# Interleaving the step sizes, the running sums and the feature transposes with the rotation loop

## The chip, the core and the metric

The kernel runs on one core of a Trainium2 chip. A core has TensorE (PE, matrix products and transposes), VectorE (DVE), ScalarE (ACT), GpSimd (POOL) and SyncE (SP, which issues the DMAs). Each takes its own instructions in order; semaphores tie them together. The metric is the device time of one execution in microseconds.

## What is computed

A decoder block on 16 sequences of 128 tokens with 128 channels: a state-space layer with rotated keys and queries, a retention-like cross attention and a quantised feed-forward layer, each with a layer norm before it and a residual sum behind it. The change touches the preparation of the state-space layer only:

```python
z, v, B_raw, C_raw, dd_dt, dd_A, trap_logits, angle_logits = [proj[..., offs[i]:offs[i + 1]] for i in range(8)]
Bm = _state_rmsnorm(B_raw, B_norm_w)[:, :, None, :] + B_bias[None, None]
Cm = _state_rmsnorm(C_raw, C_norm_w)[:, :, None, :] + C_bias[None, None]
dt = jax.nn.softplus(dd_dt + dt_bias[None, None])
A = jnp.minimum(-jax.nn.softplus(dd_A), -A_FLOOR)
trap = jax.nn.sigmoid(trap_logits)
phase = jnp.cumsum(angle_logits, axis=1)[:, :, None, :]
Bm = _apply_rotary_pairs(Bm, phase)
Cm = _apply_rotary_pairs(Cm, phase)
alpha = jnp.exp(A * dt)
beta = (1.0 - trap) * dt * alpha
gamma = trap * dt
```

The recurrence over time that follows is computed as products within a unit of 128 tokens, weighted by the exponential of differences of running sums of A * dt.

## The kernel before

A unit is one sequence; there are B = 16, in four quads of four. The order of work on each engine is the order in which the code is written; no scheduler changes it. `link(ins)` lets an instruction of DVE raise the semaphore `small` and makes the next one wait for it. The PSUM banks are named by hand, `bank[0]` to `bank[7]`.

The stretch that matters runs from 28 to 70 us:

- **Projection.** `project` puts each unit's keys, queries, step logits and angles into `bcs`. ACT sums their squares (L486, L488) and takes the root for all units, `bcstd` (L505).
- **Phases.** PE sums the angles over time (L1175, `ang_psum`). DVE reduces them to within pi in six instructions of 512 columns (L821 to L826, `pr_ready`), and ACT makes sines (L515, `sin_ready`) and cosines (L517, `cos_ready`) in `feat`.
- **Step sizes.** DVE computes softplus of 8 values per token and unit (`sp`, 128 columns): L829 to L833, a series of seven linked terms at L835 (k = 15, 13, ..., 3), L837 to L840. Then the products `sg` (L844 to L850), `w_out` scaled (L852), the sums of the absolute values of `w1` and `w2` (L857, L858), the mean of w_v (L863, L864).
- **Running sums.** PE makes them from `sg` (L1186, L1189). DVE splits them into three bf16 parts, `cumb` (L868 to L873), and makes `cval` (L876, L877). L879 is the reciprocal `bcr` of `bcstd`. PE turns `feat` (L1183, 16 transposes in banks 4 to 7) and `cumb` (L1193, 16 transposes in banks 2 and 3); ACT copies both out (L521, L525).
- **Rotation loop**, 16 steps, one a unit. DVE (`norm_bc`): two scalings by `bcr` (L886), the dot product of key and query (L891), the product with the sines (L897); after every quad a copy of four dot products (L902). POOL (`rotate`): the product with the cosines (L315), a difference (L320) and a sum (L322). PE (`project_and_turn`): the product with `w_big` (L1203) and two transposes of the rotated unit (L1213, L1214); at unit 13 also `bias_products(0)` (L1224) and `decay_exponents(0)` (L1231 to L1236). ACT (`turned`): two copies of the product (L532, and L533 with Silu), one of the transposes (L535). `bcn` has four buffers, so DVE waits for the transposes of the unit four back; the banks of PE have two.
- **Loop over units** behind it. It begins with DVE's `rotated_channels(0)` (L945, after PE's bias products), POOL's `constant_channels(0)` (L334), seven small instructions that end in `dcoef` (L954 to L960), PE's `keep_awake` (L1148, five products that are used by nobody) and `gram(0)` (L1252), ACT's first decay (L557) and DVE's first weights (L975).

## Time and profile before

| | us |
|---|---|
| median of three runs (286.46 to 287.44) | 287.34 |
| the profiled execution | 287.98 |
| its span in the profile | 286.2 |
| DVE busy | 241.2 |
| PE busy | 221.0 |
| POOL busy | 173.3 |
| ACT busy | 156.0 |

A row of the instructions in order of time has start and length in us, engine, line of the kernel, operation, what it writes and reads, shapes, and a count where several were merged; in brackets stands how long the engine had been idle and what ended that. The length of a small instruction includes fixed time at both ends, so two that are not linked overlap, and what one costs is read from start to start.

### The profile page before, as it was taken

The page shows a single profiled execution, that of the slowest core. Times are in us where ns is not written, and L with a number is a line of the kernel's source. Part 1 is how long each engine was busy: PE and PEld are TensorE (multiplying, and loading weights), DVE is VectorE, ACT ScalarE, POOL GpSimd, SP SyncE. Part 2 cuts the span into 40 slices and gives each one's busy share as a digit, 9 for nine tenths or more (in the row PEclk, how much of TensorE's full clock was granted, in tenths as well). Part 3 has the DMA queues.
Part 4 walks back from the last instruction along what each step waited for, and adds up shares of the span by engine and source line. Part 5 has one row for each costly group of instructions (what it writes and reads, how often), then busy time and mean ns, then how long its engine had stood idle before and what let it go on. Part 6 is the DMA issues. An engine that isn't in the chain of part 4 may idle for free.

```text
span 286.2 us, 4584 instructions
## 1 busy us (share of the span) xinstructions
PE 221.0 (77%) x1291; PEld 157.6 (55%) x1299; DVE 241.2 (84%) x598; ACT 156.0 (55%) x373; POOL 173.3 (61%) x232
## 2 busy tenths in 40 slices
PE   0587158998999999999749998699868668587562
PEld 0444054555999998988416654565645234254351
DVE  4488899998777999998868999989996897888953
ACT  1278646876355633544331436073138987679764
POOL 7040006997887888894699757389988259701110
PEclk9999867999999999999979999799979999689867
DMA  7581000000000000000000000000000000010011
GB/s 199 154 227 38 0 2 0 0 2 2 0 2 1 2 0 1 2 0 13 19 9 15 16 18 18 0 11 0 1 0 0 2 0 0 2 34 25 18 37 39
DMA packets 10864, 6.53 MB, mean 23 GB/s; under 512 B 2236, under 2 KB 10198, under 8 KB 10840
## 3 DMA queue, kind: packets, MB, share of 16 engines
q1 hardware_dynamic: 10840, 6.24, 7.8%
q8 instruction: 11, 0.18, 0.2%
q14 instruction: 13, 0.11, 0.1%
HBM read 5.19 MB, written 1.05 MB: 22 GB/s over the span
## 4 chain that ended last, share of the span: by engine, by line
PE 38%; DVE 34%; issue 14%; ACT 5%; POOL 5%; SPq 2%; DMA 1%; DVEq 0%; POOLq 0%; ACTq 0%
PE bank L1252 5%; PE bank L1265 5%; DVE zv L1020 5%; PE bank L1224 5%; PE bank L1165 3%; DVE bcn L886 2%; PE bank L1322 2%; PE bank L1331 2%; PE bank L1234 2%; DVE rotT L1078 2%; DVE hm L1087 2%; DVE zv L1026 1%; DVE zv L913 1%; DVE pjunk L891 1%; DMA nwx<-in_nw_row_dram 1%
## 5 line engine op out<-in xcount | busy, mean ns | idle before, releaser
L404 POOL TENSOR_TENSOR zv<-zv 128x512 f32<-128x512 f32 x32 | 38.6, 1228 | 10.7 <-DVE zv L917 10.6
L1322 PE MATMUL bank<-zv,upper 128*128 128x512 f32 x64 | 31.9, 621 | 5.3 <-POOL zv L404 5.3
L334 POOL TENSOR_TENSOR kq<-rotT,hb_col 64x1024 f32<-64x1024 f32 x16 | 30.4, 1902 | 4.4 <-DVE dcoef L960 1.8
L1020 DVE TENSOR_TENSOR zv<-bank,zv 128x512 f32<-128x512 f32 x32 | 20.7, 682 | 5.1 <-PE bank L1322 5.0
L1331 PEld LDWEIGHTS bank<-ident,zv 128*128 128x128 f32 x128 | 18.0, 209 | 11.8 <-DVE zv L1026 8.0
L945 DVE TENSOR_TENSOR kq<-bank,rotT 64x512 f32<-64x512 f32 x32 | 22.0, 686 | 1.9 <-PE bank L1224 1.4
L557 ACT ACTIVATE dec<-bank 128x512 f32<-128x512 f32 x16 | 9.6, 597 | 25.1 <-PE bank L1236 25.1
L609 ACT ACTIVATE zv<-bank 128x128 f32<-128x128 f32 x16 | 4.4, 275 | 33.1 <-issue 18.9
L441 POOL TENSOR_SCALAR hdq<-hm,wsc 128x1 f32<-128x1 f32 x16 | 4.6, 290 | 28.7 <-DVE hm L1090 28.7
L315 POOL TENSOR_TENSOR rt<-bcn,feat 128x128 f32<-128x128 f32 x16 | 7.5, 471 | 23.6 <-DVE dotq L891 23.6
L1331 PE MATMUL bank<-ident,zv 128*128 128x128 f32 x128 | 19.0, 296 | 3.4 <-DVE zv L1026 3.4
L1322 PEld LDWEIGHTS bank<-zv,upper 128*128 128x128 f32 x64 | 12.4, 197 | 16.3 <-POOL zv L404 8.9
L1026 DVE TENSOR_TENSOR zv<-zv 128x512 f32<-128x512 f32 x16 | 20.3, 1267 | 0.6
L1383 PE MATMUL bank<-vc,w 128*128 128x512 f32 x32 | 18.2, 663 | 2.0 <-DVE rotT L1080 1.2
L1252 PE MATMUL bank<-kq 128*128 128x128 f32 x128 | 17.5, 280 | 2.3 <-DVE kq L945 1.3
L1203 PE MATMUL bank<-w_big,rotT 128*128 128x512 f32 x32 | 17.7, 635 | 0.5 <-ACT zv L533 0.5
L1252 PEld LDWEIGHTS bank<-kq 128*128 128x128 f32 x128 | 15.6, 191 | 3.7 <-DVE kq L945 2.0
L1224 PE MATMUL bank<-featT,mb 128*128 128x128 f32 x128 | 16.9, 275 | 0.0
L1265 PE MATMUL bank<-vc,wgt 128*128 128x128 f32 x128 | 16.9, 275 | 0.0
L1265 PEld LDWEIGHTS bank<-vc,wgt 128*128 128x128 f32 x128 | 16.6, 192 | 0.4
L655 ACT ACTIVATE kq<-bank,eps,hr 128x512 f32<-128x512 f32 x16 | 12.5, 781 | 6.8 <-DVE hr L1092 6.5
L1224 PEld LDWEIGHTS bank<-featT,mb 128*128 128x128 f32 x128 | 15.6, 192 | 0.0
(249 smaller groups left out, 671.0 us busy)
## 6 DMA issues: line engine op xcount, KB each, us to landing
x<-in_x_dram SPq DMA_DIRECT2D x4, 256.0 KB, 3.7
hbs_row<-in_ctxT_dram SPq DMA_DIRECT2D x16, 64.0 KB, 1.9
out_dram<-xo SPq DMA_DIRECT2D x8, 128.0 KB, 1.8
w<-in_w_dram SPq DMA_DIRECT2D x2, 256.0 KB, 3.0
hb_row<-in_hb_row_dram SPq DMA_DIRECT2D x1, 260.0 KB
hbs_row<-in_hbs_row_dram SPq DMA_DIRECT2D x1, 260.0 KB
w_big<-in_w_big_dram SPq DMA_DIRECT2D x1, 256.0 KB
w_q<-in_w_q_dram SPq DMA_DIRECT2D x1, 256.0 KB, 2.9
```

The costliest lines, as they stand in the source:

```text
L334: gp.tensor_tensor(kq[rows, :, n % 2, :].rearrange("p (k h) s -> p k h s", k=2), rotT[rows, :, n, :].unsqueeze(2).broadcast_to([D - 2 * RO ...
L404: gp.tensor_tensor(outer[:, n % 2, half_, :].rearrange("p r (h e) -> p r h e", e=XE), keys[:, half_].unsqueeze(3).broadcast_to([128, XE // ...
L945: ve.tensor_tensor(kq[rows, i::2, n % 2, :].rearrange("p (k j) s -> p k j s", k=2), bank[0][side, :].rearrange("p (k j s) -> p k j s", k=2 ...
L1020: ve.tensor_tensor(prod[:, half_, :].rearrange("p r (h e) -> p r h e", e=XE), bank[4 + 2 * (n % 2) + i][:, :].rearrange("p (r h e) -> p r ...
L1026: ve.tensor_tensor(part[:, n % 2], prod[:, 0:XE // 2, :], prod[:, XE // 2:XE, :], ALU.add)\
L1203: pe.matmul(bank[4 + b % 2][:, :], xnT_all[:, n, :], w_big[:, :], start=True, stop=True)\
L1224: mm = pe.matmul(bank[0][:, i * S:i * S + S], mb[:, 2 * i:2 * i + 2, :].rearrange("p i d -> p (i d)"), featT_[:, n, :], start=True, stop=True)
L1252: mm = pe.matmul(bank[2 + n % 2][:, h * S:h * S + S], kq[:, h, n % 2, :], kq[:, H + h, n % 2, :], start=True, stop=True)
L1265: mm = pe.matmul(bank[4 + n % 2][:, h * S:h * S + S], wgt[:, n % 2, h, :], vc[:, n, pair], start=True, stop=True)
L1322: pe.matmul(bank[4 + 2 * (n % 2) + i][:, :], upper[:, :], half_.rearrange("p r d -> p (r d)"), start=True, stop=True).then_inc(s["csum_psu ...
L1331: mm = pe.matmul(bank[1][:, b * S:b * S + S], part[:, n % 2, r, :], ident[:, :], start=(r == 0), stop=(r == XE // 2 - 1))
L1383: pe.matmul(bank[2 + m % 3][:, :], w1[:, c * 128:c * 128 + 128], xdT[:, QUAD * g:QUAD * g + QUAD, :].rearrange("p b s -> p (b s)"), start= ...
```

## The change

The rotation loop is begun as soon as the phases are done. What stood between is dealt out to its steps:

- DVE: the sum over `w1` and the reciprocal `bcr` move ahead of the phases. The softplus chain from k = 15 on, the `sg` products, `w_out`, the splitting of the running sums, `cval`, the sum over `w2` and the two of w_v are spread over the steps 0 to 14, behind the sine product of each. `chain` raises `small` without waiting, and `chained` waits for it where the value is read.
- PE: the products with `w_big` run one unit ahead; the first two stand before the loop. The feature transposes follow in the steps 1 to 4, the running sums' products in step 7, their transposes in step 12, the bias products and the first decay exponents in step 14, between the transposes of units 14 and 15. The product for the weight scales stands behind the loop.
- ACT: a quad of features is copied behind the units 2 to 5, the running sums behind unit 13.
- Features and running sums use banks 6 and 7; before they used 4 to 7, and 2 and 3.

```diff
+            ve.wait_ge(s["w2_loaded"], W2)
+            ve.tensor_reduce(wab[:, 0:1], w1[...], AX.X, ALU.add, apply_absolute_value=True).then_inc(s["w_abs"], 1)
+            ve.wait_ge(s["bc_std"], 1)
+            link(ve.reciprocal(bcr[...], bcstd[...]))
...
+            def series(k):
+                chained()
+                chain(ve.scalar_tensor_tensor(out=sp[3][...], in0=sp[3][...], scalar=1.0 / k, in1=sp[6][...],
+                                              op0=ALU.add, op1=ALU.mult))
+            def step_sizes(n):
+                if n < 3:
+                    series(15 - 4 * n)
+                    series(13 - 4 * n)
+                if n == 3:
+                    series(3)
...
+            def step_sums(n):
+                if n == 8:
+                    ve.wait_ge(s["cum_psum"], 1)
+                    link(ve.tensor_copy(cum[...], bank[0][:, 0:B * H].rearrange("p (n h) -> p n h", h=H)))
+                    chain(ve.tensor_copy(cumb[:, :, 0, :], cum[...]))
...
@@ in norm_bc, behind the product with the sines
+                    step_sizes(n)
+                    step_sums(n)
+                    weight_sums(n)
...
+            big_product(0)
+            big_product(1)
+            for n in range(B):
+                if 1 <= n < B - 1:
+                    big_product(n + 1)
+                rotated_turned(n)
+                if 1 <= n <= NQ:
+                    features_turned(n - 1)
+                if n == 7:
+                    running_steps()
+                if n == 12:
+                    running_turned()
+                if n == B - 2:
+                    pe.wait_ge(s["mb_ready"], 1)
+                    pe.wait_ge(s["c_ready"], 1)
+                    bias_products(0)
+                    pe.wait_ge(s["cumT_ready"], 2)
+                    decay_exponents(0)
...
+            for n in range(B):
+                turned(n)
+                if 2 <= n <= NQ + 1:
+                    features_kept(n - 2)
+                if n == 13:
+                    running_kept()
```

On DVE, from the end of the phases on, the rows before were (`sp` and `sg` are the step sizes, `bcn` the normed keys and queries, `pjunk,dotq` their dot product, `rt` the product with the sines):

```order
L833 TENSOR_SCALAR sp<-sp 128x128
L835 SCALAR_TENSOR_TENSOR sp<-sp 128x128 x7
L837 SCALAR_TENSOR_TENSOR sp<-sp 128x128
L839 TENSOR_SCALAR sp<-sp 128x128
L840 SCALAR_TENSOR_TENSOR sp<-sp 128x128
```

and at the same place of the changed kernel stand:

```order
L854 TENSOR_SCALAR sp<-sp 128x128
L931 TENSOR_SCALAR bcn<-bcs,bcr 128x128 x2
L936 ISA pjunk,dotq<-bcn 128x128
L936 ISA dotq 128x1
L942 TENSOR_TENSOR rt<-bcn,feat 128x128
L860 SCALAR_TENSOR_TENSOR sp<-sp 128x128 x2
```

The seven terms are now pairs, each behind the sine product of a step, and the first step follows the phases and five instructions of the chain directly.

On PE, at the end of the loop, before, from unit 13 on (`bcn` is the rotated unit, `featT,mb` the bias products, the three after them the decay exponents):

```order
L1213 MATMUL bank<-ident,bcn 128x128
L1214 MATMUL bank<-ident,bcn 128x128
L1224 MATMUL bank<-featT,mb 128x128 x4
L1231 MATMUL bank<-negb,identb 128x512
L1234 MATMUL bank<-cumT,selb 128x128 x4
L1236 MATMUL bank<-nindb,cumT 128x512
L1203 MATMUL bank<-w_big,rotT 128x512
```

and in the changed kernel, from unit 14 on:

```order
L1267 MATMUL bank<-ident,bcn 128x128
L1268 MATMUL bank<-ident,bcn 128x128
L1274 MATMUL bank<-featT,mb 128x128 x4
L1281 MATMUL bank<-negb,identb 128x512
L1284 MATMUL bank<-cumT,selb 128x128 x4
L1286 MATMUL bank<-nindb,cumT 128x512
L1267 MATMUL bank<-ident,bcn 128x128
L1268 MATMUL bank<-ident,bcn 128x128
L1308 MATMUL bank<-wab,ones 128x2
```

No product with `w_big` stands behind the decay exponents any more, but they stand one unit later, with only the last unit's transposes behind them.

## Rows read from the trace of the kernel before

**Rows 1.** The page: the span.
```profile
span 286.2 us, 4584 instructions
```

**Rows 2.** The chain that ended last, in order of time: start, us, what.
```profile
28.63 1.11 PE bank L1175 x2
...
60.03 0.47 POOL rt L315
```

**Rows 3.** DVE in order of time, 28 to 44 us; columns as above.
```profile
28.59 0.29 DVE L813 TENSOR_TENSOR sp<-bcs,dtb 128x128 f32<-128x128 f32 x1
29.77 0.69 DVE L821 TENSOR_SCALAR kq<-bank 128x512 f32<-128x512 f32 x1 [0.88 <-PE bank L1175]
...
35.62 2.25 DVE L835 SCALAR_TENSOR_TENSOR sp<-sp 128x128 f32<-128x128 f32 x7
37.91 0.29 DVE L837 SCALAR_TENSOR_TENSOR sp<-sp 128x128 f32<-128x128 f32 x1
38.23 0.23 DVE L839 TENSOR_SCALAR sp<-sp 128x128 f32<-128x128 f32 x1
...
39.41 0.23 DVE L849 TENSOR_TENSOR sg<-sg,sp 128x64 f32<-128x64 f32 x1
39.56 0.22 DVE L850 TENSOR_TENSOR sg<-sg,sp 128x64 f32<-128x64 f32 x1
39.81 0.48 DVE L852 TENSOR_SCALAR w_out<-w_out,onw 128x128 f32<-128x128 f32 x2
40.21 0.68 DVE L857 TENSOR_REDUCE wab<-w 128x1 f32<-128x512 f32 x1
40.80 0.67 DVE L858 TENSOR_REDUCE wab<-w 128x1 f32<-128x512 f32 x1
...
42.39 0.23 DVE L870 TENSOR_TENSOR cumr<-cum,cumb 128x64 f32<-128x64 f32 x1
42.65 0.20 DVE L871 CAST cumb<-cumr 128x64 bf16<-128x64 f32 x1
...
43.65 0.34 DVE L879 RECIPROCAL bcr<-bcstd 128x32 f32<-128x32 f32 x1
44.03 0.48 DVE L886 TENSOR_SCALAR bcn<-bcs,bcr 128x128 f32<-128x128 f32 x2
```

**Rows 4.** DVE, the rotation loop and the start of what follows it.
```profile
44.76 0.29 DVE L897 TENSOR_TENSOR rt<-bcn,feat 128x128 f32<-128x128 f32 x1
44.97 0.70 DVE L886 TENSOR_SCALAR bcn<-bcs,bcr 128x128 f32<-128x128 f32 x2
...
46.24 0.63 DVE L886 TENSOR_SCALAR bcn<-bcs,bcr 128x128 f32<-128x128 f32 x2
...
47.12 0.40 DVE L897 TENSOR_TENSOR rt<-bcn,feat 128x128 f32<-128x128 f32 x1
47.44 0.63 DVE L886 TENSOR_SCALAR bcn<-bcs,bcr 128x128 f32<-128x128 f32 x2
...
63.44 0.40 DVE L897 TENSOR_TENSOR rt<-bcn,feat 128x128 f32<-128x128 f32 x1
63.76 0.42 DVE L902 COPY dot<-dotq 128x4 f32<-128x4 f32 x1
64.10 1.40 DVE L945 TENSOR_TENSOR kq<-bank,rotT 64x512 f32<-64x512 f32 x2
65.42 1.53 DVE L954 TENSOR_TENSOR sg<-bcs,bcr 128x64 f32<-128x64 f32 x1
66.99 0.23 DVE L955 TENSOR_TENSOR sg<-bcs,bcr 128x64 f32<-128x64 f32 x1
...
69.44 0.69 DVE L975 TENSOR_TENSOR wgt<-bank,dec 128x512 f32<-128x512 f32 x1 [0.93 <-ACT dec L557]
```

**Rows 5.** ACT in order of time.
```profile
29.18 0.32 ACT L505 ACTIVATE bcstd<-ssq,eps 128x32 f32<-128x32 f32 x1
...
35.53 0.64 ACT L515 ACTIVATE feat<-kq 128x512 f32<-128x512 f32 x1
36.07 0.71 ACT L517 ACTIVATE feat<-kq,eps 128x512 f32<-128x512 f32 x1
38.04 0.59 ACT L521 ACTIVATE featT<-bank 65x512 f32<-65x512 f32 x1 [1.26 <-PE bank L1183]
...
44.04 1.92 ACT L525 ACTIVATE cumT<-bank 12x1024 bf16<-12x1024 bf16 x2 [2.91 <-PE bank L1193]
...
66.49 0.38 ACT L532 ACTIVATE zv<-bank 128x256 f32<-128x256 f32 x1
...
67.04 0.39 ACT L535 ACTIVATE rotT<-bank 128x256 f32<-128x256 f32 x1
67.45 1.28 ACT L557 ACT_TABLE_LOAD   x1
68.74 0.60 ACT L557 ACTIVATE dec<-bank 128x512 f32<-128x512 f32 x1
```

**Rows 6.** POOL in order of time: steps 0 and 15, and what follows.
```profile
44.93 0.46 POOL L315 TENSOR_TENSOR rt<-bcn,feat 128x128 f32<-128x128 f32 x1 [22.88 <-DVE dotq L891]
45.47 0.38 POOL L320 TENSOR_TENSOR bcn<-rt 128x64 f32<-128x64 f32 x1
45.80 0.36 POOL L322 TENSOR_TENSOR bcn<-rt 128x64 f32<-128x64 f32 x1
...
64.52 0.32 POOL L322 TENSOR_TENSOR bcn<-rt 128x64 f32<-128x64 f32 x1
64.98 1.90 POOL L334 TENSOR_TENSOR kq<-rotT,hb_col 64x1024 f32<-64x1024 f32 x1
```

**Rows 7.** PE in order of time.
```profile
40.30 0.52 PE L1186 MATMUL bank<-sg,upper 128*128 128x64 f32 x2
...
62.81 1.06 PE L1224 MATMUL bank<-featT,mb 128*128 128x128 f32 x8
...
71.50 1.16 PE L1252 MATMUL bank<-kq 128*128 128x128 f32 x8 [1.28 <-DVE kq L945]
```

**Rows 8.** Busy time by stretch, PE: stretch, us, PE busy (x), clock, DMA share, GB/s.
```profile
27.10:30.50 3.40, 1.97 (x6) 1.00 0.00 0
...
33.90:37.30 3.40, 0.47 (x2) 0.50 0.00 0
37.30:40.70 3.40, 3.40 (x19) 0.50 0.02 5
```

More of the change, by code:

```diff
@@ L518, in _, with features_kept @@
             act.wait_ge(s["pad_set"], 5)
[L519 removed]
+            def features_kept(i):
                 act.wait_ge(s["featT_psum"], i + 1)
                 act.activation(featT[:, QUAD * i:QUAD * i + QUAD, :].rearrange("p n s -> p (n s)"),
[L522 to L526 removed]
@@ L528, in turned @@
-            def turned(g, first, last):
-                for b in range(QUAD):
-                    n = QUAD * g + b
-                    act.wait_ge(s["big_psum"], n + 1)
-                    act.activation(zv[:, n, DI:2 * DI], bank[4 + b % 2][:, DI:2 * DI], ACT.Copy)
-                    act.activation(sz[:, n, :], bank[4 + b % 2][:, 0:DI], ACT.Silu).then_inc(s["zv_ready"], 1)
-                    act.wait_ge(s["rotT_psum"], n + 1)
-                    act.activation(rotT[:, :, n, :], bank[2 + b % 2][:, 0:2 * S].rearrange("p (k s) -> p k s", k=2),
-                                   ACT.Copy).then_inc(s["rotT_ready"], 1)
@@ L538, in _, with running_kept @@
-            for g in range(NQ):
-                turned(g, g == 0, g == NQ - 1)
+                               bank[6 + i % 2][0:NF, :], ACT.Copy).then_inc(s["featT_ready"], 1)
+            def running_kept():
+                for i in range(2):
+                    act.wait_ge(s["cumT_psum"], i + 1)
+                    act.activation(cumT[0:12, 8 * i:8 * i + 8, :].rearrange("p n s -> p (n s)"),
+                                   bank[6 + i][0:12, :].bitcast(BF16), ACT.Copy).then_inc(s["cumT_ready"], 1)
@@ new lines, in turned @@
+            def turned(n):
+                act.wait_ge(s["big_psum"], n + 1)
+                act.activation(zv[:, n, DI:2 * DI], bank[4 + n % 2][:, DI:2 * DI], ACT.Copy)
+                act.activation(sz[:, n, :], bank[4 + n % 2][:, 0:DI], ACT.Silu).then_inc(s["zv_ready"], 1)
+                act.wait_ge(s["rotT_psum"], n + 1)
+                act.activation(rotT[:, :, n, :], bank[2 + n % 2][:, 0:2 * S].rearrange("p (k s) -> p k s", k=2),
+                               ACT.Copy).then_inc(s["rotT_ready"], 1)
@@ L744, in linked, with chain, chained @@
                 ve.wait_ge(semaphore, value)
+            def chain(ins):
+                count[0] += 1
+                ins.then_inc(s["small"], 1)
+            def chained():
+                ve.wait_ge(s["small"], count[0])
             def stats(layer, n):
@@ L847, in _ @@
-            link(ve.tensor_scalar(sg[1][...], tp[...], 0.5, 0.5, ALU.mult, ALU.add))
-            link(ve.tensor_scalar(sg[2][...], tp[...], -0.5, 0.5, ALU.mult, ALU.add))
-            ve.tensor_tensor(sg[4][...], sg[2][...], dt_, ALU.mult).then_inc(s["bb_ready"], 1)
-            link(ve.tensor_tensor(sg[3][...], sg[1][...], dt_, ALU.mult))
-            for i in range(2):
-                ve.tensor_scalar(w_out[:, i, :], w_out[:, i, :], onw[:, i:i + 1], None, ALU.mult)\
-                    .then_inc(s["wout_ready"], 1)
@@ L1175, in _, with big_product @@
             pe.matmul(bank[1][:, :], upper[:, :], bcs[:, :, CG:CG + ROT], start=True, stop=True).then_inc(s["ang_psum"], 1)
-            pe.wait_ge(s["cos_ready"], 1)
-            pe.wait_ge(s["sin_ready"], 1)
-            pe.wait_ge(s["memset_done"], 2)
-            pe.wait_ge(s["const_ready"], 1)
-            pe.wait_ge(s["extra_ready"], 1)
-            for i in range(NQ):
+            pe.wait_ge(s["bc_sq"], 2 * B)
+            def big_product(n):
+                due(pe, s["zv_ready"], n - 1)
+                pe.matmul(bank[4 + n % 2][:, :], xnT_all[:, n, :], w_big[:, :], start=True, stop=True)\
+                    .then_inc(s["big_psum"], 1)
@@ new lines, in running_steps, with running_turned @@
+            def running_steps():
+                pe.wait_ge(s["lam_ready"], 1)
+                pe.matmul(bank[0][:, 0:B * H], upper[:, :], sg[0][...], start=True, stop=True).then_inc(s["cum_psum"], 1)
+                pe.wait_ge(s["bb_ready"], 1)
+                pe.wait_ge(s["pr_ready"], 1)
+                pe.matmul(bank[1][:, 0:B * H], shift[:, :], sg[4][...], start=True, stop=True).then_inc(s["shift_psum"], 1)
+            def running_turned():
+                pe.wait_ge(s["cumb_ready"], 1)
+                pe.wait_ge(s["featT_ready"], NQ)
+                for i in range(2):
+                    for j in range(8):
+                        tr = pe.transpose(bank[6 + i][0:12, :].bitcast(BF16)[:, S * j:S * j + S],
+                                          cumb[:, 8 * i + j].rearrange("p k h -> p (k h)"), identb[:, :])
+                    tr.then_inc(s["cumT_psum"], 1)
```

131 lines of the change are left out of this document (59 added, 72 removed).

## Prediction, written before the changed kernel ran

> **What bounds the kernel now.** I read the chain of waits first, then VectorE's (DVE's) instructions in order of time, then GpSimd (POOL), ScalarE (ACT) and TensorE (PE) beside them. The span is 286.2 us [rows 1]. From 28.6 to 60 us the chain never leaves DVE except for the phase matmul, and it passes to POOL at 60.03 [rows 2]. DVE waits 0.88 us at 29.77 and from there issues without a gap until the last rotation step [rows 3, 4]. Three stretches follow each other: phases and softplus chain, 29.77 to 35.62; what the change moves, 35.62 to 44.03; the rotation loop, 44.03 to 64.10. The reader is to see that DVE is full in all three. Interleaving can shorten the sum only by filling waits between DVE instructions; that PE and ACT idle in the middle stretch is not by itself worth anything.
>
> **The front of the stretch.** DVE's wait of 0.88 us for the phase matmul now holds the reduction of w1 (40.21 to 40.80, 0.59 us from start to start) and the reciprocal (43.65 to 44.03, 0.38) [rows 3]. They start at 28.84, when the row at 28.59 lets the next go; the reduction ends its turn at 29.43, the reciprocal's input (ACT's square root) lands at 29.50 [rows 5], and with 0.35 us for reciprocal and link the phase chain starts at 29.89 instead of 29.77: 0.12 us later, for 0.97 us that no longer stands behind it. The weights that the reduction waits for cost nothing: the stretch before shows the loads over by 26 us [rows 8]. L833 is then issued without a link, and 0.12 us is won (next paragraph). So the loop starts at 29.89 - 29.77 - 0.12 = 0 after 35.62, that is 8.41 us before its 44.03.
>
> **What the loop gets in return.** 8.41 us was spent between 35.62 and 44.03; without the two that moved ahead, 7.44 us. All of it now stands between rotation steps. A linked small instruction holds the next for its whole run: 0.29 from L837 to the reader behind it takes (38.23 - 37.91) = 0.32, L870 to L871 0.26. An unlinked one does not: L849 to L850 is 0.15, and L897 to L886 is 0.21 [rows 3, 4]. So a link costs 0.11 to 0.12 us. In the changed order ten links fall away because a rotation step stands between writer and reader (k = 13, 9 and 5 of the series, L837, L840, one of the two tanh halves, L850, L869, L871 and the sum for w_v); the other half of the pairs stay linked inside one step. 10 x 0.115 = 1.15, so the loop grows by 7.44 - 1.15 = 6.29 us, and ends 8.41 - 6.29 = **2.12 us earlier, if DVE runs as freely as before**.
>
> The Trainium skill ("VectorE: DVE Perf Modes", "The DRAIN you can't avoid") says that a Vector instruction waits for the pipeline to empty whether or not a semaphore stands behind the one before, and that eight copies with and without semaphores took the same time. The rows above differ from it: 0.15 against 0.26 for the same shape. By the page the 1.15 and the 0.12 would be lost; it returns as a rival.
>
> **Contention with POOL.** This is the disputed term. With POOL idle a rotation step takes 0.94 us on DVE (44.03 to 44.97); with POOL beside it 1.20 (46.24 to 47.44) [rows 4]. Sixteen steps at 0.94 and four dot copies, 0.14 each if they were like other small unlinked ones, make 15.6 us; the loop took 20.07. So 4.5 us, 0.26 a step and 0.20 for each copy (0.34 where 0.14 would do), is DVE held up by POOL's three instructions of the step. The rows show where: the pair of L886 takes 0.48 without POOL and 0.70 when POOL's L315 has just begun, and in the running loop 0.63; the product L897 takes 0.29 alone and 0.40 behind POOL [rows 4, 6]. POOL starts L315 about 0.17 after DVE starts L897, that is just when DVE now issues the first moved instruction. L315 costs what follows 0.22, and POOL's two others, 0.54 and 0.87 later [rows 6], meet the second moved instruction and the next pair. Each of them costs between 0 (where the instruction of DVE is between its reads) and 0.15 (what the pair of L886 loses in the running loop); I take 0.10. That is 0.42 a step for the eleven steps whose moved work reads SBUF twice or is a fast copy (0 to 7, 9, 10, 14). The other five carry nothing, a reduction or a copy out of PSUM; L945, which reads PSUM, is not held by POOL at 64.98 [rows 4, 6]; 0.15 each. With 0.20 for each dot copy: 11 x 0.42 + 5 x 0.15 + 4 x 0.20 = 6.2 us, against 4.5. **1.7 us is given back**. Both ends are kept: 0, if the same 48 POOL instructions cost DVE the same in all, and 2.8, if both later meetings cost 0.15 (11 x 0.52 + 0.75 + 0.80 = 7.3). I take 0.42 since the first meeting is the one that a row shows in just this place. The last L897 then starts at 63.44 - 2.12 + 1.7 = 63.0: 0.4 earlier.
>
> **What hides the rest.** In a step of some 1.8 us ACT has 0.94 us of copies (66.49 to 67.04 and its 0.39) and in four steps a copy of turned features of 0.59 [rows 5]; the table load for Silu, 1.28 us, falls before step 1. PE has one product of 1.0 and two transposes (1.1 from product to product) and in four steps four more transposes [rows 7]. PE starts at the low clock: granted 0.50 from 33.9 to 37.3, and it came up in the stretch after 3.4 busy us; the same 3.7 us of low clock now lie at steps 0 to 2 [rows 8]. DVE only waits for transposes three steps back, so nothing is late. The sines end at 36.17 [rows 5], 36.29 with the shift, and DVE's first L897 asks at 35.62 + 0.73 = 36.35; the cosines end at 36.9, where POOL could have begun at 36.5, and steps longer than its 1.2 us give that back. One wait is added inside the loop, for the running sums at step 8, with the rest of step 8 to 15 queued behind it: DVE asks some 1.9 us after step 7's L897 (0.40 for w_out, 0.34 for the dot copy, 1.2 for a step), POOL ends 1.4 after it (64.84 for 63.44) [rows 4, 6], and PE adds 0.25 of transposes and two small products, 0.5 [rows 7]: at most 0.2 late, within the ends above.
>
> **The tail.** Count from the last L897, T. Before: POOL's constant channels end at T + 3.44 (66.88) and release L954, which took 1.53 us; the coefficients end at T + 5.1, and DVE waits till T + 6.0 (69.44) for ACT's first decay [rows 4, 6]. ACT was late because PE put bias products (62.81) and two projections ahead of the last transposes, so that rotT of the last unit was copied at T + 3.6 (67.04) and the table load (1.28) and exponential (0.60) followed [rows 5, 7]. Now PE has the projections done. ACT's line is: the copy of step 13 ends at T - 0.4, then the two copies of the running sums, 1.92 us, to T + 1.5, steps 14 and 15 to T + 3.35, table load and exponential to T + 5.25. PE's bias products of unit 0 end at T + 1.2, so L945 runs from there to T + 2.6, still before POOL's T + 3.44. So the weights start at T + 5.3 instead of T + 6.0: **0.7 us**, and the loop over units that follows is paced by PE (its next gram product at 71.50 waited for DVE [rows 7]). The bounds are 0 and 0.8 (the coefficients at T + 5.1 end it).
>
> **Sum.** 0.4 + 0.7 = 1.1 us. Profiled time 287.98 - 1.1 = 286.9; the profiled execution stands 0.64 above the median of the three runs, 287.34, so the median is forecast at **286.2**, 0.4% less. Of the 8 us that the loop starts earlier, most does not reach the end.
>
> **Rivals.**
> A. Contention is not raised. POOL has the same 48 instructions and is busy 1.2 us of 1.8 where it was busy throughout, so the collisions may only be spread thinner: 2.1 + 0.7 = 2.8 us, 284.5. For it: in the steps 8, 11, 12, 13 and 15 nothing new collides. Against it: the first instruction after L897 meets L315 by position, in every other step.
> B. Slower: POOL holds DVE to the end of its instruction. L954 shows it: 1.53 us where L955 has 0.23, over just as POOL's 1.90 ends [rows 4, 6]. The Trainium skill ("SBUF — State Buffer", "Who interferes with whom") has this as its rule: the pair of ports shared by VectorE and GpSimd is locked for a whole instruction, and two SBUF inputs suffice. As a mechanism of this loop: POOL's 0.46, 0.38 and 0.36 each catch a moved instruction in their middle, 0.6 us a step in place of 0.26, 16 x 0.34 = 5.4; 2.1 + 0.7 - 5.4 makes 2.6 us slower, 289.9. It decides from 0.52 us a step ((2.8 + 1.44) / 16 above 0.26), where the loss passes 1.4 us. The rows at 46.24 speak against it: a step with three such meetings lost 0.26.
> C. The clock or the queue of PE makes the tail late: at the granted 0.50 the bias products (1.06 in the row at 62.81) would take about twice that, and the projections too, L945 slips past POOL's end by 2 us or so and the 0.7 is gone: 0.4 - 2 = 1.6 us slower, 288.9. Against it: stretches with PE busy 60% of the time kept the high clock (27.1 to 30.5, 1.97 of 3.4) [rows 8].
> D. Links are worth nothing (the page's rule): the 1.27 goes, 1.1 - 1.3 = 0.2 us slower, 287.5.
>
> **Chances.** Forecast (gain 0.2 to 1.4 us): 0.42. A, or much of it (gain over 1.4): 0.38. B: 0.07. C: 0.05. D and small losses: 0.08. A measurement of this kernel tells 0.5%, 1.44 us, from no change. The predicted time is that of the forecast. The range takes in A with the larger tail (2.1 + 0.8) and the near half of C, and the far end of the contention (2.1 - 2.8 + 0 = 0.7 slower): 284.4 to 288.3; the forecast's own is 285.9 to 287.1. Faster by over 0.5% 0.38, within 0.5% 0.51, slower 0.11.
>
> **What would show it.** First pair of rotation steps at 35.6 on DVE; phases from 29.9. Steps of 1.9 to 2.0 us at 0 to 2 (0.94 + 0.54 + 0.42), 1.1 to 1.2 at 15; POOL idle for 0.4 to 0.8 us in most steps. Last L897 near 63.0 (61.3 for A, over 65 for B). Weights of unit 0 at T + 5.3. I am wrong if DVE waits inside the loop for PE or ACT by more than 0.3 us in all, if a step with two series terms takes under 1.75 (A) or over 2.1 (B), or if the gain that stands at 70 us is lost or grows later.

## The result, and the profile after

| | before | changed |
|---|---|---|
| median of 20 runs each, us | 287.22 | 284.28 |
| ratio, with 95% interval | | 0.9908 (0.9886 to 0.9930) |
| profiled execution, its span | 287.98, 286.2 | 282.64, 280.9 |

The changed kernel is 2.6 us faster by the ratio (0.92% of 287.34), 2.9 by the medians. 0.9908 times the 287.34 of the three runs is 284.7, inside the range of 284.4 to 288.3 at its low end; the median itself lies 0.1 below it, so the range held only just. It is the time of rival A (284.5), not of the forecast (286.2).

The first lines of the page of the changed kernel answer to [rows 1] and the table of before: less DVE time (238.6 against 241.2), less PE time (217.1 against 221.0), the same POOL time.

```profile
span 280.9 us, 4584 instructions
PE 217.1 (77%) x1291; PEld 153.8 (55%) x1299; DVE 238.6 (85%) x598; ACT 154.9 (55%) x373; POOL 173.8 (62%) x232
```

**The stretch of the change.** DVE of the changed kernel in order of time, against [rows 3, 4]: the two moved instructions, then the first rotation step, one step with two terms, step 8, and what follows the loop.

```profile
27.90 0.29 DVE L830 TENSOR_TENSOR sp<-bcs,dtb 128x128 f32<-128x128 f32 x1
28.11 0.68 DVE L833 TENSOR_REDUCE wab<-w 128x1 f32<-128x512 f32 x1
28.84 0.35 DVE L835 RECIPROCAL bcr<-bcstd 128x32 f32<-128x32 f32 x1
29.23 0.69 DVE L842 TENSOR_SCALAR kq<-bank 128x512 f32<-128x512 f32 x1
...
34.83 0.23 DVE L854 TENSOR_SCALAR sp<-sp 128x128 f32<-128x128 f32 x1
34.97 0.47 DVE L931 TENSOR_SCALAR bcn<-bcs,bcr 128x128 f32<-128x128 f32 x2
...
39.50 0.92 DVE L860 SCALAR_TENSOR_TENSOR sp<-sp 128x128 f32<-128x128 f32 x2
40.34 0.53 DVE L931 TENSOR_SCALAR bcn<-bcs,bcr 128x128 f32<-128x128 f32 x2
...
50.26 0.28 DVE L942 TENSOR_TENSOR rt<-bcn,feat 128x128 f32<-128x128 f32 x1
51.12 0.23 DVE L897 COPY cum<-bank 128x64 f32<-128x64 f32 x1 [0.57 <-PE bank L1248]
...
61.88 0.29 DVE L942 TENSOR_TENSOR rt<-bcn,feat 128x128 f32<-128x128 f32 x1
...
63.50 1.41 DVE L993 TENSOR_TENSOR kq<-bank,rotT 64x512 f32<-64x512 f32 x2 [0.98 <-PE bank L1274]
64.83 0.46 DVE L1002 TENSOR_TENSOR sg<-bcs,bcr 128x64 f32<-128x64 f32 x1
...
67.30 0.69 DVE L1023 TENSOR_TENSOR wgt<-bank,dec 128x512 f32<-128x512 f32 x1 [0.45 <-ACT dec L565]
```

Absolute times shift by up to 1.5 us from trace to trace before anything that the change touches (L830 starts between 27.5 and 29.0), so I count from that start, a. The stretches end at the first phase instruction (L842), the first rotation step (L931), the last sine product (T) and the first weights. The row "again" is a second trace of the same changed kernel.

| us | a to phases | to first step | to T | to weights | sum |
|---|---|---|---|---|---|
| before | 1.18 | 14.26 | 19.41 | 6.00 | 40.85 |
| before, again | 1.18 | 14.25 | 19.40 | 6.12 | 40.95 |
| changed | 1.33 | 5.74 | 26.91 | 5.42 | 39.40 |
| changed, again | 1.33 | 5.73 | 26.31 | 5.42 | 38.79 |

So the change is worth 1.45 us here with the wait at step 8, and 2.06 without it; 1.1 was forecast. On the clock of before the last sine product starts at 62.6 and 62.0, where 63.0 was forecast and 61.3 for rival A. The two profiled executions are 5.3 us apart, however.

**The other 3.9 us.** 0.69 lies ahead of a, in code that is the same. The rest comes after 145 us. Two marks on PE show it: the first product of running sums that waits 4.5 us for POOL, and the mean product that waits 0.78 for ACT. First before, in two traces, then the changed kernel, in two.

```profile
147.15 3.37 PE L1322 MATMUL bank<-zv,upper 128*128 128x512 f32 x4 [4.50 <-POOL zv L404]
...
215.51 1.10 PE L1344 MATMUL bank<-zv,gmean 128*128 128x512 f32 x2 [0.78 <-ACT vc L633]
```
```profile
146.13 2.93 PE L1322 MATMUL bank<-zv,upper 128*128 128x512 f32 x3 [4.49 <-POOL zv L404]
...
212.20 1.10 PE L1344 MATMUL bank<-zv,gmean 128*128 128x512 f32 x2 [0.78 <-ACT vc L633]
```
```profile
144.96 3.37 PE L1388 MATMUL bank<-zv,upper 128*128 128x512 f32 x4 [4.50 <-POOL zv L404]
...
210.43 1.10 PE L1410 MATMUL bank<-zv,gmean 128*128 128x512 f32 x2 [0.78 <-ACT vc L641]
```
```profile
145.18 3.78 PE L1388 MATMUL bank<-zv,upper 128*128 128x512 f32 x4 [4.49 <-POOL zv L404]
...
213.06 1.10 PE L1410 MATMUL bank<-zv,gmean 128*128 128x512 f32 x2 [0.78 <-ACT vc L641]
```

From a to the first mark before takes 118.56 and 118.61, the changed kernel 117.06 and 116.45: the gain of 1.5 to 2.1 us stands unchanged at 145 us. From mark to mark the same instructions take 68.36 and 66.07 before, 65.47 and 67.88 after. In all 14 traces of this study this stretch takes either 65.4 to 66.1 (seven of them) or 67.7 to 68.4 (seven), with the unchanged kernel in both groups. TensorE's granted clock differs between the two traces of the changed kernel, first the late one, then the early one (stretch, us, PE busy, clock, DMA share, GB/s).

```profile
179.20:182.60 3.40, 2.67 (x13) 0.63 0.00 0
...
209.60:213.00 3.40, 2.68 (x12) 0.58 0.00 0
```
```profile
179.20:182.60 3.40, 1.08 (x8) 1.00 0.00 0
...
209.60:213.00 3.40, 2.62 (x7) 1.00 0.00 0
```

The late one falls towards the lower of the two levels twice, the early one never. Eight products in the first of the two falls take longer behind the same wait:

```profile
178.19 1.99 PE L1420 MATMUL bank<-w_xo,rgT 128*128 128x128 f32 x8 [2.32 <-DVE rgT L1082]
```
```profile
176.90 1.16 PE L1420 MATMUL bank<-w_xo,rgT 128*128 128x128 f32 x8 [2.32 <-DVE rgT L1082]
```

Whether that costs time is read from DVE. The starts of the same instructions of DVE in both traces:

| DVE, us | late | early | later by |
|---|---|---|---|
| L965 | 144.81 | 144.60 | 0.21 |
| L959 | 152.45 | 151.16 | 1.29 |
| L765 | 182.79 | 181.50 | 1.29 |
| L1119 | 212.43 | 211.13 | 1.30 |
| L1074 | 216.64 | 214.12 | 2.52 |

The fall near 180 us costs nothing, although the eight products take 0.8 longer: nothing that DVE waits for comes later. The one near 210 costs 1.2. The other 1.1 is lost before 152 us, where the clock is low in both, but for longer in the late one (0.76, 0.50 and 0.73 in three stretches from 142.4 on, against 0.97, 0.53 and 1.00). So it is not the number of falls that separates the groups. The kernel with a fourth instruction of POOL (below) is late with one fall (0.50 from 181.7 to 185.1): its DVE takes 11.31 us from 182.89 on for what takes 8.75 in the early trace. The first one with TensorE kept awake (below) is early with one (0.50 from 177.3 to 180.7). What seems to count is whether DVE stands behind PE where the clock falls.

Compared within one group the gain is that of the stretch: the two late traces, 287.98 before and 285.51 changed, are 2.5 apart, the two early ones, 284.48 and 282.64, 1.8.

### The profile page after: what moved, and what is told of

Read it like the earlier page. It is cut to its first block, busy times and chain, and to the rows that moved or that the text cites. A ratio compares the mean times of both kernels' runs of the same rounds, so it can differ in the third digit from the quotient of the medians.

```text
span 280.9 us, 4584 instructions
## 1 busy us (share of the span) xinstructions
PE 217.1 (77%) x1291; PEld 153.8 (55%) x1299; DVE 238.6 (85%) x598; ACT 154.9 (55%) x373; POOL 173.8 (62%) x232
## 4 chain that ended last, share of the span: by engine, by line
PE 48%; DVE 24%; issue 11%; ACT 8%; POOL 5%; SPq 2%; DMA 1%; DVEq 0%; POOLq 0%; ACTq 0%
PE bank L1388 6%; PE bank L1318 5%; PE bank L1331 5%; PE bank L1274 4%; PE bank L1397 3%; PE bank L1229 3%; DVE zv L1068 3%; PE bank L1213 2%; DVE rotT L1126 2%; DVE hm L1135 2%; PE bank L1284 2%; DVE xn L786 1%; ACT kq L663 1%; PE bank L1449 1%; PE bank L1376 1%
## 5 line engine op out<-in xcount | busy, mean ns | idle before, releaser
L404 POOL TENSOR_TENSOR zv<-zv 128x512 f32<-128x512 f32 x32 | 40.3, 1282 | 7.7 <-DVE zv L965 4.2
L993 DVE TENSOR_TENSOR kq<-bank,rotT 64x512 f32<-64x512 f32 x32 | 22.0, 686 | 2.9 <-PE bank L1274 2.4
L1397 PEld LDWEIGHTS bank<-ident,zv 128*128 128x128 f32 x128 | 17.1, 197 | 10.3 <-issue 6.3
L1397 PE MATMUL bank<-ident,zv 128*128 128x128 f32 x128 | 17.4, 280 | 2.6 <-DVE zv L1074 2.6
L1229 PE MATMUL bank<-w_big,rotT 128*128 128x512 f32 x32 | 18.5, 668 | 0.2 <-ACT zv L537 0.2
L1074 DVE TENSOR_TENSOR zv<-zv 128x512 f32<-128x512 f32 x16 | 17.7, 1105 | 0.6
```

The costliest lines, as they stand in the source:

```text
L404: gp.tensor_tensor(outer[:, n % 2, half_, :].rearrange("p r (h e) -> p r h e", e=XE), keys[:, half_].unsqueeze(3).broadcast_to([128, XE // ...
L993: ve.tensor_tensor(kq[rows, i::2, n % 2, :].rearrange("p (k j) s -> p k j s", k=2), bank[0][side, :].rearrange("p (k j s) -> p k j s", k=2 ...
L1074: ve.tensor_tensor(part[:, n % 2], prod[:, 0:XE // 2, :], prod[:, XE // 2:XE, :], ALU.add)\
L1229: pe.matmul(bank[4 + n % 2][:, :], xnT_all[:, n, :], w_big[:, :], start=True, stop=True)\
L1397: mm = pe.matmul(bank[1][:, b * S:b * S + S], part[:, n % 2, r, :], ident[:, :], start=(r == 0), stop=(r == XE // 2 - 1))
```

## The experiments

Ratios are against the kernel before, run beside each. "Stretch" is the sum of the table above, a to weights.

**The same two kernels again.** No edit; the first is the changed kernel, the second the kernel before.

> The changed kernel once more, for a second trace. Theory L (the gain is made between the phases and the first gram product of unit 1, the rest of the difference between the two first traces is TensorE's clock in the later loops and differs from run to run): from DVE's first addition of step sizes to the gram product of unit 1 the time is 41.5 us again (42.9 in the kernel before), ratio 0.990. Theory R (the later loops gain too, in every run): from that gram product to the end the time is 211.5 us again, against 214.7 before.

> The kernel before, for a second trace. From DVE's first addition to the gram product of unit 1 42.9 us again (nothing there depends on the clock's phase); from there to the end 212 to 214.7 us, as in the other kernels, whose later loops are the same.

Measured: 0.9924 (0.9891 to 0.9957) and 0.9948 (0.9902 to 0.9995), the latter for a program identical to its own reference, from four runs. From DVE's first addition to the gram product of unit 1 are 40.84 us in the changed kernel (41.5 was expected; the wait at step 8 is missing) and 43.01 before; from there to the end 214.1 instead of the 211.5 of its first trace, and 212.2 before instead of 214.7. The later loops gain nothing of their own, so theory L holds. Medians of this kernel therefore differ between groups of runs by 0.5% more or less, beyond what one interval says, and below I read steps from the traces' stretches, which repeat within 0.1 us (but for the wait at step 8).

**Only the front.** The order of before, with the sum over w1 and the reciprocal ahead of the phases.

```diff
+            ve.wait_ge(s["w2_loaded"], W2)
+            ve.tensor_reduce(wab[:, 0:1], w1[...], AX.X, ALU.add, apply_absolute_value=True).then_inc(s["w_abs"], 1)
+            ve.wait_ge(s["bc_std"], 1)
+            link(ve.reciprocal(bcr[...], bcstd[...]))
             ve.wait_ge(s["ang_psum"], 1)
```

> The kernel before with one part of the change: the sum over w1 and the reciprocal of the norms moved ahead of the phases. By the rows the phases start 0.12 us later and 0.97 us falls away behind them: 0.85 us less, ratio 0.997. Rival: the gain of the whole change is made here and interleaving gives nothing, then the ratio is near 0.991.

Measured: 1.33, 13.30, 19.39, 5.99: 40.01, which is 0.84 less than before, where 0.85 was worked out. Ratio 0.9952 (0.9919 to 0.9985). The filled wait of 0.88 is worth nearly its whole length and is 40% of the 2.06.

**Links closed again.** Each moved instruction waits for the one before it, as it did before.

```diff
             def chain(ins):
-                count[0] += 1
-                ins.then_inc(s["small"], 1)
+                link(ins)
             def chained():
-                ve.wait_ge(s["small"], count[0])
+                pass
```

> The changed kernel with every chained instruction of DVE waited for at once, so that the ten links that the change leaves open are closed again. By the rows before a link costs 0.11 to 0.12 us: 1.2 us more than the changed kernel, ratio to the kernel before 0.994 to 0.995. Rival, the pipeline empties in any case: no difference, ratio 0.990.

Measured: to the first step 5.86 instead of 5.73, to T 26.99 (without 0.16 of wait at step 8) instead of 26.31, to the weights 5.31; ratio 0.9926 (0.9893 to 0.9959), which can't be told from the 0.9924 of the changed kernel beside it; what follows is read from the traces. The open link of L833 is worth the 0.12 that was claimed (0.13). Those inside the loop gave 0.68 of 1.15: links are worth something, so rival D is dead, but 0.07 each, not 0.115. DVE at a step with two terms shows where the rest goes, first with the link closed, then in the second trace of the changed kernel:

```profile
40.18 0.91 DVE L859 SCALAR_TENSOR_TENSOR sp<-sp 128x128 f32<-128x128 f32 x2
41.13 0.48 DVE L930 TENSOR_SCALAR bcn<-bcs,bcr 128x128 f32<-128x128 f32 x2
```
```profile
40.32 0.92 DVE L860 SCALAR_TENSOR_TENSOR sp<-sp 128x128 f32<-128x128 f32 x2
41.16 0.53 DVE L931 TENSOR_SCALAR bcn<-bcs,bcr 128x128 f32<-128x128 f32 x2
```

From the terms to the next pair are 0.95 with the link and 0.84 without, the 0.11 that I had counted; but the pair, which starts sooner against POOL, then takes 0.53 instead of 0.48. The 0.68 is the net of both; 1.2 us in all was expected, 0.8 came.

**A fourth instruction of POOL in every step.** A product of two SBUF operands whose result nobody reads.

```diff
+                    gp.tensor_tensor(wgt[...].rearrange("p b h t -> p (b h t)")[:, 2 * ROT * n:2 * ROT * n + 2 * ROT],
+                                     ones[:, 0:2 * ROT], ones[:, 0:2 * ROT], ALU.mult).then_inc(s["idle_done"], 1)
+                    gp.wait_ge(s["idle_done"], n + 1)
```

> The changed kernel with a fourth GpSimd instruction in each rotation step (a product of 64 columns, both inputs in SBUF, whose result nobody reads). The loop on DVE took 26.3 us from its first scaling to its last product with the sines. If a meeting with GpSimd costs DVE about 0.1 us wherever it falls, it takes 27.9 us. Rival, GpSimd's instructions mostly fall between DVE's reads once DVE is longer than GpSimd: under 26.7 us.

Measured: to T 26.10, against 26.31 without it; ratio 0.9887 (0.9844 to 0.9931). Sixteen more instructions of POOL cost DVE nothing in the loop; the weights come 0.23 later behind it (5.65), so the stretch is 38.82. DVE and POOL of this kernel at step 2:

```profile
39.59 0.70 DVE L862 SCALAR_TENSOR_TENSOR sp<-sp 128x128 f32<-128x128 f32 x2
```
```profile
39.61 0.53 POOL L315 TENSOR_TENSOR rt<-bcn,feat 128x128 f32<-128x128 f32 x1 [0.31 <-DVE dotq L938]
```

The two terms took 0.92 in the changed kernel (the row at 39.50 above), where POOL began 0.04 before them; here POOL begins 0.02 after them, they take 0.70, and POOL's own product grows from 0.41 to 0.53. Who pays hangs on which of the two is first.

How much is paid shows when the ends are compared. POOL and DVE of the changed kernel at step 6, then POOL in the tail, where DVE's L1002 (64.83, 0.46, above) has begun meanwhile:

```profile
46.96 0.41 POOL L315 TENSOR_TENSOR rt<-bcn,feat 128x128 f32<-128x128 f32 x1 [0.69 <-DVE dotq L936]
```
```profile
47.00 0.45 DVE L886 TENSOR_TENSOR sg<-sg,sp 128x64 f32<-128x64 f32 x1
```
```profile
63.32 1.89 POOL L334 TENSOR_TENSOR kq<-rotT,hb_col 64x1024 f32<-64x1024 f32 x1
```

Both products of DVE end 0.08 us after POOL's instruction, and L954 of the kernel before, which took 1.53, ends so too (66.95 and 66.88 by the rounded rows, [rows 4, 6]). In all 14 traces, from the start of the rotation loop to the first weights, 215 instructions of DVE with two inputs in SBUF begin while one of POOL runs. Every one ends 0.08 us (64 columns) or 0.15 (128 columns) after POOL's. So in the loop, too, the instruction that comes second stands until the first is done. It loses little there because POOL's are short and often nearly over. That is rival B's mechanism; what fell is its price of 0.6 us a step for every instruction of POOL.

**PE's order: sums, tail, both.** The running sums' products ahead of unit 7's transposes; the transposes of the sums, their copies, bias products and decay exponents one unit earlier; and both.

```diff
@@ sums
+                if n == 7:
+                    running_steps()
                 rotated_turned(n)
...
-                if n == 7:
-                    running_steps()
@@ tail
-                if n == 13:
+                if n == 12:
                     running_kept()
...
-                if n == 12:
+                if n == 11:
                     running_turned()
-                if n == B - 2:
+                if n == B - 3:
```

> The changed kernel with the running sums' two products ahead of the transposes of unit 7 on TensorE. One trace of the changed kernel had DVE wait 0.57 us for them at step 8, the other had not. Theory: the wait came from products and transposes that TensorE had to catch up after it had run at the lower clock until 43 us, and the sums stood last in that queue; with the sums first DVE does not wait at step 8 at whatever clock, and the loop takes 26.3 us. Rival: DVE waits for the sums whatever stands ahead of them, 0.3 us or more.

> The changed kernel with the turns of the running sums one unit earlier on TensorE and ScalarE, and bias products and first decay one unit earlier on TensorE. Theory: DVE's wait of 0.97 us for the bias products goes, but gives nothing by itself, since the first product after it waits for GpSimd's constant channels anyway; the weights come when the coefficients do, 5.1 us after the last product with the sines instead of 5.4, so the gram product of unit 1 is 0.3 us earlier (7.2 after it, not 7.5). Rival: the whole 0.97 is won, 6.5 after it.

> Both of the moves on TensorE and ScalarE together: from DVE's first addition of step sizes to the gram product of unit 1 it takes 40.5 us (changed kernel 40.85, or 41.46 with the wait at step 8; before 42.9), ratio to the kernel before 0.991. Rival: the moves collide and it takes 41 us or more.

Measured: stretches of 38.82, 38.81 and 39.54; ratios 0.9859 (0.9822 to 0.9896), 0.9895 (0.9857 to 0.9934), 0.9895 (0.9857 to 0.9934). With the sums early no wait at step 8 was seen, but nor was one in the second trace of the changed kernel; and with both edits it came back, at 0.75 us. So the place of the sums in PE's order does not decide it, and my theory that it did fell. To the gram product of unit 1 the kernel with both edits took 41.6 us for the 40.5 expected, as its rival had it, but through this wait. The busy time of PE by stretch does tell the traces apart: first the second trace of the changed kernel (no wait), then the kernel with both edits (0.75).

```profile
40.20:43.60 3.40, 3.40 (x17) 0.77 0.00 0
```
```profile
40.20:43.60 3.40, 3.40 (x10) 0.50 0.00 0
43.60:47.00 3.40, 3.40 (x16) 0.78 0.02 5
```

PE is full in both, and at the lower level it gets fewer products done (10 rows against 17). Over all kernels with the changed loop, the granted clock of 40.2 to 43.6 us sorts the waits at step 8:

| clock, 40.2 to 43.6 | kernels | wait at step 8, us |
|---|---|---|
| 0.50 | both edits; closed links | 0.75; 0.16 |
| 0.56 | changed | 0.57 |
| 0.70 to 0.82 | sums, changed again, fourth instruction, tail | none |
| 1.00 | four with TensorE kept awake | none |

(With closed links DVE itself comes 0.3 us later to step 8.) The clock comes up at a different time in each execution, and where it does so late, PE is a step behind by step 8.

The tail edit takes away the wait of L993 (0.98) and wins nothing: the first half of what was expected came, the second, weights at 5.1 instead of 5.4, did not (5.42). DVE of that kernel, and POOL's constant channels beside it:

```profile
62.58 1.40 DVE L993 TENSOR_TENSOR kq<-bank,rotT 64x512 f32<-64x512 f32 x2
63.91 1.53 DVE L1002 TENSOR_TENSOR sg<-bcs,bcr 128x64 f32<-128x64 f32 x1
...
67.45 0.69 DVE L1023 TENSOR_TENSOR wgt<-bank,dec 128x512 f32<-128x512 f32 x1 [0.45 <-ACT dec L565]
```
```profile
63.46 1.90 POOL L334 TENSOR_TENSOR kq<-rotT,hb_col 64x1024 f32<-64x1024 f32 x1
```

The constant channels run from 63.46 to 65.36. L1002 starts 1.4 us before they are done and stands until 65.44, when they are: 1.53 us for a product of 64 columns that takes 0.23 undisturbed (L955, [rows 4]). The wait has changed its name only. The end is set by ACT's decay in both.

**TensorE kept awake.** 26 products that nobody uses, in PE's idle time ahead of the loop.

```diff
             big_product(1)
+            keep_awake(6, 26)
             for n in range(B):
```

> The changed kernel with 26 products that nobody uses between TensorE's first two projections and the first transposes. With the sums' products moved ahead DVE still waited 0.75 us in a run in which the clock came up at 46 us, so the order alone is not the cause. Theory: the lower clock at steps 0 to 3 is; with TensorE kept busy from 31 to 37 us the granted clock stays 1.00 there, the transposes are never late, DVE does not wait at step 8, and the loop takes 26.3 us. Rival: the backlog is of the order or of ScalarE, and the wait of 0.5 us or more appears at the full clock too.

> e_awake once more. Its median was 0.7% below that of the changed kernel, while its trace shows 40.86 us from DVE's first addition to the gram product of unit 1, as the changed kernel without the wait. If only the wait of 0 to 0.75 us at step 8 is gone, the ratio to the kernel before lies at 0.991 to 0.993 this time, and the 0.983 was the spread of medians (the kernel before against itself gave 0.995). If the products do more, it is at 0.983 to 0.986 again.

Measured, first and second group: ratios 0.9834 (0.9799 to 0.9869) and 0.9862 (0.9820 to 0.9904), to T 26.32 and 26.31, no wait at step 8. The clock by stretch in the first:

```profile
33.40:36.80 3.40, 3.40 (x17) 1.00 0.00 0
36.80:40.20 3.40, 1.97 (x9) 1.00 0.00 0
40.20:43.60 3.40, 3.26 (x19) 1.00 0.00 0
```

The last row of the table above is made by an edit, not by chance, and so speaks for the clock as the cause of the wait: with it high, none of the four traces with these products (the two below have them too) has it, and PE waits 0.39 us for POOL before unit 7, where in the first trace of the changed kernel it has not waited for POOL since unit 0. This is strong and not final: of the seven traces of the changed loop without the products four have no wait either. But the stretch (38.80 in the first) is only that of the second trace of the changed kernel, while the ratios are 0.5% to 0.9% better than its 0.9908 and 0.9924. Avoiding a wait of 0.6 us in some executions does not make that. Both traces happen to be of the early group (66.1 and 65.5 from mark to mark); whether the products make that likelier I can't tell from two, and the next two kernels, which have them as well, are both of the late one. This stays open. The times of the runs seem to show the two groups as well: of the eleven runs of the last kernel below, five took 281.4 to 282.4 us, five 284.7 to 285.7 and one 283.95, so the median of a few runs hangs on how many fall on either side.

**The decay sooner.** All of the above, and PE's decay exponents behind the last transposes; then the same with ACT's copies of the running sums behind units 11 and 12, one each.

```diff
@@ first kernel
+            keep_awake(6, 26)
...
-                if n == B - 2:
+                if n == B - 3:
                     bias_products(0)
-                    pe.wait_ge(s["cumT_ready"], 2)
-                    decay_exponents(0)
+            pe.wait_ge(s["cumT_ready"], 2)
+            decay_exponents(0)
@@ second kernel, in ACT's loop
-                if n == 13:
-                    running_kept()
+                if n == 11 or n == 12:
+                    running_kept(n - 11)
```

> The products of e_awake, the sums' products ahead of the transposes of unit 7, their turns one unit earlier, the bias products behind unit 13 and the first decay exponents behind the last transposes. In e_tail ScalarE's first decay stayed late since TensorE waited for the copied sums with a projection behind. Now the last transposes are turned 1.8 us after the last product with the sines, the decay is there at 4.1, and the weights come with the coefficients at 5.1: the gram product of unit 1 at 7.2 instead of 7.5, from DVE's first addition to it 40.5 us, ratio to the kernel before 0.990. Rival: the tail stays at 7.5 because GpSimd paces it.

> As e_best, with ScalarE's two copies of the running sums, 0.95 us each, in two steps (11 and 12) instead of both behind unit 12. In e_best TensorE's last projection waited 0.82 us for ScalarE, which had both copies ahead of its values, so the last transposes came late again. Theory: with the copies apart no step of ScalarE is longer than DVE's, the first decay is there 4.1 us after the last product with the sines, the weights follow the coefficients at 5.1, and the gram product of unit 1 comes at 7.2 (changed kernel 7.48): 40.5 us from DVE's first addition. Rival: 7.48 again, since something else than ScalarE's copies sets the last transposes.

Measured: T to weights 5.38 and 5.00 (the gram product of unit 1 at 7.49 and 7.11, where 7.2 was expected of both); stretches 38.76 and 38.40; ratios 0.9866 (0.9830 to 0.9902) and 0.9889 (0.9846 to 0.9932). In the first, PE's last projection waits for ACT, which has both copies of the sums (1.90) ahead of what it waits for:

```profile
62.69 1.12 PE L1229 MATMUL bank<-w_big,rotT 128*128 128x512 f32 x2 [0.82 <-ACT zv L537]
```

With the copies apart, ACT has the decay ready before DVE asks. ACT and DVE of the second kernel:

```profile
66.14 0.60 ACT L564 ACTIVATE dec<-bank 128x512 f32<-128x512 f32 x1
```
```profile
67.07 0.23 DVE L1007 TENSOR_TENSOR dcoef<-dpar,sg 128x64 f32<-128x64 f32 x1
67.33 0.69 DVE L1022 TENSOR_TENSOR wgt<-bank,dec 128x512 f32<-128x512 f32 x1
```

The weights follow the coefficients without a wait, and the end is now set by POOL's constant channels, that is by the 1.53 of L1001 and the six behind it. This is the best stretch of the study, 2.45 us under before, though its median is not the best.

## Why the prediction came out as it did

The time is 1.5 us under the forecast (by the ratio) and the sign is right: the step that failed is the size of one term, contention with POOL. That the measured time still lies in the range is because the range was drawn to take in rival A.

1. **What bounds it.** Right. DVE is full from the phases to T in every trace, but for the wait at step 8 in some; what was won was won from its waits, its links and the tail.
2. **The front.** Right: 0.15 later for 0.12, first step at 35.66 on the clock of before (a at 28.59, and 1.33 and 5.74) for 35.62. The written sum was slightly off: 29.50 + 0.35 is 29.85, not 29.89, and the phases began at 29.92 on that clock.
3. **The loop's growth without contention.** 6.29 was 7.44 - 1.15. The 1.15 alone was too high by the run with links closed (0.68), but that run measures a link net of the meeting with POOL behind it. What can be measured cleanly is the sum: the loop grew by 6.90 (26.31 - 19.41), so contention gave back 6.90 - 6.29 = **0.6 us where 1.7 was taken**, inside its bounds of 0 and 2.8. That is the mistake, and it is 1.1 of the 1.5 us.
4. **Where it was too dear.** Quiet time is 0.94 a step and what the moved instructions took before, less the opened links. The eleven steps lost 0.37 over it instead of 0.42, the other four up to T 0.125 instead of 0.15, and the three copies of dot products up to T 0.05 or less instead of 0.20. The first is 0.6, the last some 0.5. The charge for the copies did not fit the kernel before either: 16 x 0.26 + 4 x 0.20 is 5.0, not the 4.5 measured. There a step with a copy took 1.54 from pair to pair where others took 1.20, but the next one only 1.02 and the one after it 1.27: four steps took 5.03 for 4 x 1.20, so the copy cost 0.23 in all, that is 0.09 over its 0.14. Groups of DVE's lines from 35 to 63 us in the changed kernel (count, busy us, mean ns):

```profile
L942 DVE TENSOR_TENSOR rt<-bcn,feat 128x128 f32<-128x128 f32 x16 | 4.8, 301 | 0.0
...
L860 DVE SCALAR_TENSOR_TENSOR sp<-sp 128x128 f32<-128x128 f32 x7 | 2.9, 412 | 0.1
...
L950 DVE COPY dot<-dotq 128x4 f32<-128x4 f32 x4 | 1.2, 289 | 0.0
```

   The moved terms pay: 412 ns where they took 292 (0.29) alone. But the sine product is paid back, 301 for 0.40, and the copy too, 289 for 0.42 [rows 4], since POOL is through with its step, or nearly, before they come. A meeting costs what POOL's instruction still has to run, as the fourth instruction showed. I had charged the new ones (rightly: pair of terms 0.92 for 0.61, so 0.31, and 0.06 in the pair of L931) and kept all the old ones beside them. The steps 1 and 2, from L931 to L931, took 2.08 and 1.83 for the 1.9 to 2.0 forecast; step 0 took 1.46, because POOL waited for the cosines and met nothing.
5. **What hides the rest.** Wrong by 0.57 in the first trace, where "at most 0.2 late" was said for step 8, and right (no wait) in the second. I had the low clock at steps 0 to 2 but took only its length from before, 3.7 us (in the first trace it lasts to 43 us, eight into the loop: 0.50 from 36.8 to 40.2, then 0.56), and not that PE, once behind, hands a late product from step to step. PE of the changed kernel near the start of the loop, at the lower level, and from step 6 on:

```profile
38.24 2.07 PE L1229 MATMUL bank<-w_big,rotT 128*128 128x512 f32 x2
...
49.57 1.12 PE L1229 MATMUL bank<-w_big,rotT 128*128 128x512 f32 x2 [0.17 <-ACT zv L537]
...
50.75 0.33 PE L1248 MATMUL bank<-sg,upper 128*128 128x64 f32 x2
```

   From the first rotation step to L1248 are 15.78 us here and 15.08 in the second trace; DVE's step 8 comes at 15.29 and 15.28. Only PE is late. "DVE waits in the loop for more than 0.3 us" was one of the marks for being wrong, and it came.
6. **The tail.** 0.58 for 0.7. ACT's line was right in its parts (table load at T + 3.4, decay to T + 5.3), the weights at T + 5.42. The bias products did end later than T + 1.2 (L993 starts at T + 1.62) and it cost nothing, for the reason that the tail edit shows.
7. **Rivals.** A had the right time for partly the right reason: 0.6 of contention is nearer to its 0 than to 1.7, and the collisions were, as it said, spread thinner and not multiplied. B had the right mechanism at the wrong price. The Trainium skill ("SBUF — State Buffer", "Who interferes with whom") has the pair of ports locked for a whole instruction, by issue order. The traces agree, in the loop (0.45 for 0.23 at step 6) and at L1002 in the tail (1.53 for 0.23); but a step lost 0.37 and not 0.6. C's clock came, in the loop and not in the tail, and cost 0.6 and not 2. D fell to the run with links closed: 38.79 with open links, 39.65 with closed ones, of which 0.16 is the wait at step 8. What the Trainium skill says of eight copies ("VectorE: DVE Perf Modes", "The DRAIN you can't avoid"), that a semaphore costs nothing, does not hold for instructions as small as these. The same section adds that a next instruction that is not held starts earlier, and that is what the rows show (0.15 against 0.26).
8. **The sum.** With 0.6 in place of 1.7, and the tail at 0.58, the local gain is 2.1 us, and the same way of counting gives 285.2 to 285.3. The measured time is another 0.5 to 0.6 lower by the ratio. I can't give it a place in the stretch; a group's median is uncertain by about as much, as the identical program showed.

## What to carry to other kernels

When work is dealt out between other instructions of a full engine, count first what really vanishes (a filled wait, an opened link, a late tail) and treat contention as moved, not added: a neighbour with the same instructions meets new ones and leaves old ones alone. To price one meeting, compare the ends of the two instructions: here the second ended a fixed 0.08 or 0.15 us after the first. When an engine idles before a loop that it must keep pace with, ask at which clock it enters the loop, and for how many steps it stays behind. And before reading half a per cent from two traces, find the first mark behind the changed stretch and see whether the rest, which is the same code, takes the same time in both.

## What was not expected of the hardware

- The same program takes one of two courses, 2.3 us apart, through the same stretch of 66 us. It is most of the scatter between profiled executions and larger than the change. In the pair of traces followed here the time goes where TensorE's granted clock is low while DVE stands behind PE (1.1 us before 152, 1.2 near 210); a fall in between, near 180, costs nothing. What picks the course was not found.
- Sixteen more two-input instructions of POOL in a loop where DVE never rests cost DVE nothing (26.10 against 26.31 us); POOL's own product stretched from 0.41 to 0.53.
- A two-input instruction of DVE begun while one of POOL runs stands until that ends, beside short ones as beside the long one: all 215 of them in 14 traces end 0.08 us (64 columns) or 0.15 (128) after it, whether they took 0.3 us or 1.53. The two sums of weights over columns in the loop (L917, L920) begin under POOL's too and were not stretched (0.68 and 0.28, before 0.67 and 0.28).
